# Two conv layers on 384 channels: order of the qkv input's preparation, the first loads against the clearing, and the projection bias folded into the group norm

### Which function is being tuned?

```python
# layer 0
def _L0_conv_ref(x, w_qkv, b_qkv, w_dw, b_dw, w_proj, b_proj, temperature, a1, a2, a3, a4):
    b, c, h, w = x.shape
    qkv = jnp.einsum('bchw,oc->bohw', x, w_qkv) + b_qkv[None, :, None, None]
    hs, ws = (h // DS, w // DS)                       # DS = 2
    qkv = qkv.reshape(b, 3 * c, hs, DS, ws, DS).max(axis=(3, 5))
    qkv = lax.conv_general_dilated(qkv, w_dw, (1, 1), 'SAME', feature_group_count=3 * c, ...)   # 3 x 3
    qkv = qkv + b_dw[None, :, None, None]
    q, k, v = jnp.split(qkv, 3, axis=1)
    ...                                               # 8 heads, q and k made unit vectors over the pixels
    attn = jnp.einsum('bhcn,bhdn->bhcd', q, k) * temperature[None]
    out = _topk_softmax(attn, C // 2) @ v * a1 + ... + _topk_softmax(attn, C * 4 // 5) @ v * a4
    out = jax.nn.gelu(out.reshape(b, c, hs, ws), approximate=False)
    out = jnp.repeat(jnp.repeat(out, DS, axis=2), DS, axis=3)
    return jnp.einsum('bchw,oc->bohw', out, w_proj) + b_proj[None, :, None, None]

# layer 1: 13 x 13 and 3 x 3 depthwise convolutions and the identity, each with a batch norm
def _L1_conv_ref(x, w_large, w_small, ...):
    return _bn(_dwconv(x, w_large, 6), ...) + _bn(_dwconv(x, w_small, 1), ...) + _bn(x, ...)

x = x + _L0_conv_ref(_gn(x), ...)
x = x + _L1_conv_ref(_gn(x), ...)
```

### What was edited?

- In the qkv stage the input of chunk 2 is loaded ahead of the clearing (and not behind it), and normalised before the first unit begins; norms run one chunk further ahead than before: chunk 2t+3 at slots 13 to 15 and chunk 2t+4 at 33 to 35.
- The low halves move from slots 8, 10, 12, 24, 26, 28 to slots 3, 5, 11, 19, 23, 27, the high halves from 5, 6, 7, 21, 22, 23 to 0, 1, 2, 17, 18, 21; the pieces of the Toeplitz bands and the order of v's stores and the loads move with them.
- In the projection stage ScalarE's pass that adds the projection bias in PSUM is gone: VectorE waits for the projection's matmuls themselves. The bias is added once to the channel means in the second group norm, and taken off the mean that the second layer subtracts. The order of the pieces is another, with the projection's matmuls in nine pieces.

```diff
@@ -113,7 +113,7 @@
 
         @block.tensor
         def _(pe):
-            pe.wait_ge(chan_ready, CB)
+            pe.wait_ge(chan_ready, CB if offset is None else CB + 1)
             for o in range(CB):
                 for b in range(CB):
                     ins = nc.tensor.matmul(avg[:, o:o + 1], member[:, b, o * P:(o + 1) * P], chan[:, b, 0:1],
...
@@ -146,6 +146,9 @@
             for b in range(CB):
                 V.bn_aggr(chan[:, b, :], stats[:, b, :, :].rearrange("p n s -> p (n s)")).then_inc(chan_ready, 1)
             dve.wait_ge(chan_ready, CB)
+            if offset is not None:
+                V.tensor_tensor(chan[:, :, 0], chan[:, :, 0], offset[:, :], ALU.add).then_inc(chan_ready, 1)
+                dve.wait_ge(chan_ready, CB + 1)
             dve.wait_ge(avg_done, 1)
 
             chained(V.tensor_copy(mean[:, :], avg[:, 0:CB]))
...
@@ -420,13 +423,13 @@
 
             for b in range(CB):
                 load(1, b)
+            for b in range(CB):
+                load(2, b)
             sp.wait_ge(blank_made, 1)
             for b in range(CB):
                 for lo, n in ((0, TH - 1), (TH - 1 + KL, JR - KL - TH + 1)):
                     sp.dma_start(toep_dram[b * P:(b + 1) * P, :, lo * RUN:(lo + n) * RUN],
                                  blank[:, 0:n * RUN].unsqueeze(1).broadcast_to([P, TW, n * RUN])).then_inc(blank_out, 16)
-            for b in range(CB):
-                load(2, b)
 
             def step(t, par, inner=False):
                 def store(i):
@@ -437,15 +440,18 @@
                     sp.dma_start(vdst[:, i, bass.ds(u * UX, n)], dw[:, ring(up, QK + i), 0:n]).then_inc(v_out[i], 16)
 
                 prev = inner or t >= 1
+                more = inner or 2 * t + 3 < STEPS
                 if prev:
                     store(0)
-                    store(1)
-                if inner or 2 * t + 3 < STEPS:
+                if more:
                     load(t * 2 + 3, 0)
                 if prev:
+                    store(1)
+                if more:
+                    load(t * 2 + 3, 1)
+                if prev:
                     store(2)
-                if inner or 2 * t + 3 < STEPS:
-                    load(t * 2 + 3, 1)
+                if more:
                     load(t * 2 + 3, 2)
                 if inner or 2 * t + 4 < STEPS:
                     for b in range(CB):
@@ -462,9 +468,9 @@
 
         @block.scalar
         def _(act):
-            NORM_AT = {1: (0, 0), 2: (0, 1), 3: (0, 2), 17: (1, 0), 18: (1, 1), 19: (1, 2)}
-            HIGH_AT = {5: (0, 0), 6: (0, 1), 7: (0, 2), 21: (1, 0), 22: (1, 1), 23: (1, 2)}
-            BAND_AT = {s: (n // 6, n % 6) for n, s in enumerate((9, 10, 11, 13, 14, 15, 25, 26, 27, 29, 30, 31))}
+            NORM_AT = {13: (3, 0), 14: (3, 1), 15: (3, 2), 33: (4, 0), 34: (4, 1), 35: (4, 2)}
+            HIGH_AT = {0: (0, 0), 1: (0, 1), 2: (0, 2), 17: (1, 0), 18: (1, 1), 21: (1, 2)}
+            BAND_AT = {s: (n // 6, n % 6) for n, s in enumerate((5, 6, 7, 9, 10, 11, 22, 23, 25, 27, 29, 31))}
 
             def norm(t, b):
 
...
@@ -546,6 +552,8 @@
                 for b in range(CB):
                     norm(h, b)
                     high(h, 0, h, b)
+            for b in range(CB):
+                norm(HALF, b)
             act.wait_ge(zeroed, 4)
             act.wait_ge(pad_made, 1 + 2 * CB)
 
@@ -570,9 +578,9 @@
                         elif o < 0 and live and prev:
                             halo(t - 1, o + QO)
                     if live and s in NORM_AT:
-                        h, b = NORM_AT[s]
-                        if inner or 2 * t + 2 + h < STEPS:
-                            norm(t * 2 + 2 + h, b)
+                        ahead, b = NORM_AT[s]
+                        if inner or 2 * t + ahead < STEPS:
+                            norm(t * 2 + ahead, b)
                     if live and s in HIGH_AT:
                         h, b = HIGH_AT[s]
                         if inner or 2 * t + 2 + h < STEPS:
@@ -607,7 +615,7 @@
         @block.vector
         def _(dve):
             V = nc.vector
-            LOW_AT = {8: (0, 0), 10: (0, 1), 12: (0, 2), 24: (1, 0), 26: (1, 1), 28: (1, 2)}
+            LOW_AT = {3: (0, 0), 5: (0, 1), 11: (0, 2), 19: (1, 0), 23: (1, 1), 27: (1, 2)}
             BEGIN = 6
 
             V.tensor_scalar(sx[:, :], rstd[:, :], SCALE, None, ALU.mult).then_inc(prep, 1)
...
@@ -982,7 +989,8 @@
 
 
 
-        ORDER = ("A0", "A1", "T0", "T1", "A2", "T2", "T3", "T4", "Y0", "T5", "T6", "Y1", "T7", "T8", "Y2", "T9", "T10", "T11")
+        ORDER = ("A0", "T0", "A1", "T1", "A2", "T2", "T3", "Y0", "T4", "Y1", "Y2", "T5", "Y3", "T6", "Y4", "T7",
+                 "Y5", "T8", "Y6", "T9", "Y7", "T10", "Y8", "T11")
 
         @block.scalar
         def _(act):
@@ -1005,12 +1013,7 @@
                             act.wait_ge(proj_done, t * CB)
                         act.wait_ge(att_done, t * CB + n + 1)
                         nc.scalar.activation(ge[:, n, :], abank[n][:, 0:PX], ACT.Gelu).then_inc(gelu_done, 1)
-                    elif kind == "Y" and (inner or t < STEPS):
-                        act.wait_ge(proj_done, t * CB + n + 1)
-                        nc.scalar.activation(ybank[n][:, 0:PX], ybank[n][:, 0:PX], ACT.Identity,
-                                             bias=bp[:, n:n + 1]).then_inc(y_ready, 1)
-
-            act.wait_ge(c_in, 32)
+
             run(act, step)
             for n in range(NRUN):
                 evacuate(STEPS, n)
@@ -1038,7 +1041,7 @@
                         if inner or t >= 1:
                             dve.wait_ge(tr_done, t * NRUN - NRUN + (b + 1) * RPB)
                             dve.wait_ge(st_done, t * CB - CB + b + 1)
-                        dve.wait_ge(y_ready, t * CB + b + 1)
+                        dve.wait_ge(proj_done, t * CB + b + 1)
                         for r in range(2):
 
                             add(par, b, par, r, PAD + r, 1)
@@ -1093,21 +1096,22 @@
                                                    start=k == 0, stop=k == len(need[n]) - 1)
                         ins.then_inc(att_done, 1)
                     elif kind == "Y" and (inner or t < STEPS):
+                        o, b = n // CB, n % CB
                         if n == 0:
                             pe.wait_ge(gelu_done, t * CB + CB)
-                        if inner or t >= 1:
-                            pe.wait_ge(x1_done, t * CB - CB + n + 1)
-                        for b in range(CB):
-                            ins = nc.tensor.matmul(ybank[n][:, 0:PX], wp[:, b, n * P:(n + 1) * P], ge[:, b, :],
-                                                   start=b == 0, stop=b == CB - 1)
-                        ins.then_inc(proj_done, 1)
+                        if b == 0 and (inner or t >= 1):
+                            pe.wait_ge(x1_done, t * CB - CB + o + 1)
+                        ins = nc.tensor.matmul(ybank[o][:, 0:PX], wp[:, b, o * P:(o + 1) * P], ge[:, b, :],
+                                               start=b == 0, stop=b == CB - 1)
+                        if b == CB - 1:
+                            ins.then_inc(proj_done, 1)
 
             run(pe, step)
             for n in range(NRUN):
                 patches(STEPS, STEPS % 2, n)
 
 
-def stage_kernels(nc, kern, scale, shift, mean, rstd, toep_dram, const_dram):
+def stage_kernels(nc, kern, scale, shift, mean, rstd, bp, toep_dram, const_dram):
 
 
     with ExitStack() as ctx:
...
@@ -1177,7 +1181,7 @@
             V.tensor_tensor(parts[1], kern[:, :, mid, :], parts[0], ALU.subtract).then_inc(pad_ready, 1)
             make(dve, 0, V.tensor_copy)
 
-            chained(V.tensor_copy(cst[:, :, 0], mean[:, :]))
+            chained(V.tensor_tensor(cst[:, :, 0], mean[:, :], bp[:, :], ALU.subtract))
             chained(V.tensor_scalar(cst[:, :, 1], rstd[:, :], SCALE, None, ALU.mult))
             chained(V.tensor_tensor(cst[:, :, 2], mean[:, :], shift[:, 0, :], ALU.add))
             chained(V.tensor_tensor(cst[:, :, 2], cst[:, :, 2], shift[:, 1, :], ALU.add))
```

More of the change, by code:

```diff
@@ L84, in address, with group_affine @@
     return elements
-def group_affine(nc, tag, stats, member, mean, rstd, ahead=None):
+def group_affine(nc, tag, stats, member, mean, rstd, ahead=None, offset=None):
     with ExitStack() as ctx:
@@ L868, in _, with project_start @@
             ins.then_inc(turned, 1)
-def project_start(nc, ctx, x3, v_dram, wpT, b_proj):
+def project_start(nc, ctx, x3, v_dram, wpT, b_proj, bp):
     def sb(name, shape, dt=F32):
@@ L882, in project_start @@
     wp = sb("wp", [P, CB, C])
-    bp = sb("bp", [P, CB])
     c_in, zeroed = sem("c_in"), sem("zeroed")
@@ L908, in project_start @@
     start = Shared()
-    start.vb, start.xb, start.x1, start.wp, start.bp = vb, xb, x1, wp, bp
+    start.vb, start.xb, start.x1, start.wp = vb, xb, x1, wp
     start.c_in, start.zeroed, start.v_in, start.x_in = c_in, zeroed, v_in, x_in
@@ L930, in sem @@
             return ctx.enter_context(nc.semaphore(f"pr_{name}"))
```

(11 more changed lines are left out.)

### What did one profiled run look like?

One profiled execution on the slowest core, in us unless ns is written; L12 is line 12 of the kernel. 1 busy time (PEld: TensorE's weight loads), 2 busy tenths in 40 slices (PEclk: granted clock), 3 DMA queues, 4 the chain that ended last, 5 costly groups with the idle time before them and its releaser, 6 DMA issues. The chain is left out here.

```text
span 3156.6 us, 51308 instructions
## 1 busy us (share of the span) xinstructions
PE 2745.8 (87%) x18393; PEld 2009.8 (64%) x18393; DVE 2437.0 (77%) x3335; ACT 1408.2 (45%) x1799; POOL 27.5 (1%) x43
## 2 busy tenths in 40 slices
PE   0049999999999999999965888875999999999998
PEld 0035665665665665665643555544999999999998
DVE  7938899989989989999976888866666666666663
ACT  0024445455545555543223777773444444444442
POOL 0010000000000000000000000000000000000000
PEclk9999999999999999999987999986999999999999
DMA  9961112112112112111005999977999998889986
GB/s 359 415 239 60 47 41 81 55 50 82 54 50 82 54 50 82 54 49 36 16 19 193 324 319 318 327 253 212 279 283 277 281 284 283 280 276 282 283 254 185
DMA packets 231368, 565.73 MB, mean 179 GB/s; under 512 B 30928, under 2 KB 137008, under 8 KB 228144
## 3 DMA queue, kind: packets, MB, share of 16 engines
q1 hardware_dynamic: 213936, 496.89, 49.2%
q10 hardware_dynamic: 17280, 66.85, 5.6%
HBM read 402.95 MB, written 160.73 MB: 179 GB/s over the span
## 5 line engine op out<-in xcount | busy, mean ns | idle before, releaser
L1453 PE MATMUL cv_cb<-cv_hi,cv_toep 128*128 128x288 f16 (+1 forms) x4608 | 910.1, 290 | 31.6 <-DVE cv_lo L1387 29.0
L724 PE MATMUL qk_qb<-qk_xhi,whi 128*128 128x384 f16 x2592 | 847.9, 327 | 75.3 <-DVE qk_pool L631 61.0
L644 DVE SCALAR_TENSOR_TENSOR qk_dw<-qk_pool,qk_wd,qk_dw 128x768 f32<-128x768 f32 (+2 forms) x864 | 836.4, 1008 | 25.1 <-ACT qk_dw L514 25.0
L724 PE MATMUL qk_qb<-qk_xlo,whi 128*128 128x384 f16 x2592 | 847.3, 327 | 0.0
L724 PE MATMUL qk_qb<-qk_xhi,wlo 128*128 128x384 f16 x2592 | 847.0, 327 | 0.0
L1453 PE MATMUL cv_cb<-cv_lo,cv_toep 128*128 128x288 f16 (+1 forms) x2304 | 667.7, 290 | 0.0
L1453 PEld LDWEIGHTS cv_cb<-cv_hi,cv_toep 128*128 128x128 f16 x4608 | 523.1, 114 | 91.3 <-DVE cv_lo L1387 29.1
L631 DVE TENSOR_REDUCE qk_pool<-qk_qb 128x192 f32<-128x768 f32 x432 | 411.5, 953 | 111.0 <-PE qk_qb L724 99.7
L1341 ACT ACTIVATE cv_res<-cv_cb,cv_cst 128x288 f32<-128x288 f32 x384 | 191.8, 501 | 555.5 <-PE cv_cb L1453 555.5
L724 PEld LDWEIGHTS qk_qb<-qk_xhi,whi 128*128 128x128 f16 x2592 | 254.1, 98 | 252.9 <-DVE qk_pool L631 75.4
L1399 DVE COPY cv_rows<-cv_bb 128x512 f32<-128x512 f32 x216 | 145.9, 687 | 323.4 <-PE cv_bb L1434 323.4
(11 more groups left out here) (137 smaller groups left out, 2290.4 us busy)
## 6 DMA issues: line engine op xcount, KB each, us to landing
cv_toep<-toeplitz_scratch SPq DMA_DIRECT2D x384, 384.0 KB, 4.8
patch_scratch<-pr_turned SPq DMA_DIRECT2D x75, 832.0 KB, 7.9
cv_raw<-patch_scratch SPq DMA_DIRECT2D x24, 2600.0 KB, 10.9
st_x<-in_x SPq DMA_DIRECT2D x24, 2304.0 KB, 17.0
qk_xf<-in_x SPq DMA_DIRECT2D x72, 768.0 KB, 4.2
pr_xb<-in_x SPq DMA_DIRECT2D x24, 2304.0 KB, 9.8
out<-cv_rows ACTq DMA_DIRECT2D x72, 768.0 KB, 5.6
pr_vb<-v_scratch SPq DMA_DIRECT2D x24, 576.0 KB, 4.1
```

The lines of the kernel that those rows point to most:

```text
L644: V.scalar_tensor_tensor(acc, pool[:, o, r + y:r + y + n, x:x + PW], wd[:, o, k:k + 1], acc, ALU.mult, ALU.add).then_inc(taps_done, 1)
L724: ins = nc.tensor.matmul(qbank[s % NQB][:, h, 0:2 * W], w[:, b, o * P:(o + 1) * P], x[:, par, j // 2, b, at_row:at_row + 2 * W], start=n = ...
L1453: ins = nc.tensor.matmul(out, toep[:, c % NTOEP, :].rearrange("p (s m v) -> p s v m", s=NS, m=P)[:, s, u * 2 + part], x[:, par, c, u:u + O ...
```

### What were the times without the change?

| | us |
|---|---|
| median of 3 runs | 3161.54 |
| profiled execution, its time | 3158.36 |
| its span in the profile | 3156.6 |
| TensorE busy in the span | 2745.8 (87%) |
| VectorE busy in the span | 2437.0 (77%) |
| ScalarE busy in the span | 1408.2 (45%) |

### What did the forecast say?

It took TensorE and VectorE, nearly balanced, to bound the qkv stage and the DMA engines the projection. Gains of 36 + 20 + 2 = 58 us gave 3161.5 - 58 = 3103.5 us; predicted 3103 us, range 3084 to 3128 us.

### Did it help?

Faster: a run takes 3.0% less time than it did.

The kernel takes 3066.65 us after the change (median of 4 runs, 3064.32 to 3068.1), against 3160.97 us before: a ratio of 0.9702 (95% interval 0.9685 to 0.9718), 94.3 us less.

A forecast was written before the change was run, and what follows sets the result against it.

The forecast's parts named there:

- the price of the bunched low halves: qkv stage: 39.1 us of TensorE's waits for VectorE's maximum, from low halves two slots apart; 36 us expected back.
- The mechanism: qkv stage: three low halves two slots apart among plain slots put VectorE behind, so TensorE waits for a free PSUM pair.
- the start: Start of the qkv stage: TensorE's one wait of 21.9 us, from ScalarE's late first tap; 20 us counted as gained.
- The worry that chunk 3 would now be late: qkv stage: chunk 3, now behind the clearing, is asked for ten slots later, about when the clearing ends.
- the qkv stage as a whole: qkv stage: 36 us gained from the low halves' new slots and 20 us from the start.
- the projection: Projection stage: 2 us gained at head and tail, as DMA engines are busy for 0.99 at 326 GB/s, bytes unchanged.
- the sum: Whole kernel: 36 + 20 + 2 = 58 us off 3161.5 us, giving 3103.5 us.

### Why was the prediction right in its direction and too small in its size?

**The main cause of the 94.3 us.** Two thirds lie in the qkv stage (1429.4 to 1366.9 us) and one third in the projection (430.8 to 401.0 us). In the qkv stage the largest part is where VectorE's low halves stand: with them alone put back two slots apart, the changed kernel took 3107.6 instead of 3066.7 us, its qkv stage 37.8 us more, and TensorE's waiting for VectorE's maximum rose from 5.5 to 38.4 us. (A low half is VectorE's fp16 remainder of the input that the next matmuls need; VectorE makes six in each of the stage's 12 units, beside the 2 x 2 maximum that frees TensorE's PSUM banks. A slot is one such maximum with TensorE's 18 matmuls for it, into one of two pairs of PSUM banks; the Gram passes are TensorE's products of q and k, and a first tap is the first product of the depthwise convolution, which ScalarE makes and VectorE goes on from.) In the projection the main cause is the new order of TensorE's work: alone it took 19.9 us off the kernel before.

**Right: the price of the bunched low halves.** The forecast took the 39.1 us that TensorE waited in short waits and expected 36 us of it back. A unit fell from 117.2 to 113.3 us, 3.9 us in each of the 11 units that prepare a next one, and the edit that bunches the low halves again cost 37.8 us of the stage. The mechanism, VectorE falling behind where low halves come close together, holds too. A low half costs VectorE 1.75 us; in a plain slot VectorE is some 0.2 us faster than TensorE, since its work repeats every 2.73 us when it is behind and TensorE's every 2.92. In two slots it wins back 0.4 us, so three low halves in a row add up. Even in four slots it wins back only 0.8 us; the rest is held by the two PSUM pairs until TensorE's extra work, behind which VectorE has time to spare (2.15 us behind a Gram pass, 0.77 us behind transposes). With low halves four slots apart, at slots in which TensorE has no such work, the kernel took 3077.0 us: 10 us more than with five of six beside it, 30 us less than bunched. Spacing is most of the gain, and the exact coincidence with Gram passes or transposes the smaller part; as four of the six were still only one slot away, how much spacing is worth far from such work is not shown.

**Right: the start, its size in part.** ScalarE stood 38.0 us before a load that was queued behind the clearing of the scratch, and TensorE lost 21.9 us by it; 20 us were forecast as gained. The worry that chunk 3 would now be late came true without a cost: ScalarE waited 10.6 us for it, in time that TensorE didn't need it. What the forecast did not see is that the two parts of the qkv change are tied. With the load of chunk 2 alone put back behind the clearing the changed kernel took 3100.3 us, 33.7 us more, since the first low half now stands at slot 3, three slots ahead of the first tap at which VectorE used to stop: TensorE's one wait grew to 29.9 us. In the kernel before, issuing the six clearing transfers kept SyncE busy for 31.11 us, so that the load was issued only at 220.0 us, 14.6 us before ScalarE could go on. The Trainium skill, DMA: Bandwidth & Descriptors, Queues, rings and completion order, says that each DMA engine takes a ring's descriptors in order; by that rule a load asked for behind the clearing comes behind the clearing's descriptors, and the trace agrees, with ScalarE's wait of 37.9 us. How much of the wait is the issuing and how much the ring was not parted.

**Too small: the qkv stage as a whole.** 36 and 20 us were forecast and the stage gave 62.5 us, 6.5 more. The forecast priced a wait at the idle time that the profile books for it. TensorE's waits for the maximum fell by 55.5 us, as good as forecast, but its busy time for the same matmuls fell too, from 1368.7 to 1360.0 us, and with the low halves bunched again it was back at 1366.6 us. The granted clock is not the reason: from 400 to 1200 us it was 1.00 in the kernel before and in the changed one, and a recorded matmul took 775.3 / 4981 = 0.1557 us of busy time before and 795.9 / 5140 = 0.1548 us after. So each of some 45 short waits cost more than it was booked at, about 0.15 us (6.6 us over the 42 waits that the bunching adds); why is not shown, and as the ends of matmuls are modelled in the profile, part of the idle time may stand there as busy.

**Wrong: the projection.** The forecast gave it 2 us, because the DMA engines were busy for 0.99 of the time at 326 GB/s and the bytes stayed the same. This step failed: the projection gave 29.8 us, and that is 28 of the 36 us by which the sum was short. After the change the same engines showed a share of 1.04 and 349 GB/s, and, more to the point, in the kernel before with only one of three input blocks loaded the share fell to 0.72 and the time stayed at 3159.0 us (3159.3 before), with TensorE's waits for a transpose bank at 29.5 us in 300 us in both. The Trainium skill, Perfetto Trace Analysis, Identifying the Most-Contended Engine, warns of just this: with 16 DMA engines occupancy is misleading. By that rule the share is no proof of a bound, and these runs agree, with a share of 0.72 in place of 0.99 beside an unchanged time.

**What set the projection's pace instead** was TensorE together with its hand-over of transposes to ScalarE. The transposes go through two PSUM banks, and the old order had two or three runs of transposes back to back; at the third TensorE waited for ScalarE's copy: 29.5 us in a stretch of 300 us, or 1.7 us in each step of 16.9 us. With the matmuls of the projection cut into nine pieces and put between the runs, the wait fell to 14.7 us and the kernel took 3139.4 us, 19.9 us less; with the bias pass gone as well it fell to 6.7 us, and TensorE was busy for 97.4 of 100 us. The bias pass alone, taken out of the old order, gave nothing (3158.1 against 3160.5 us, ratio 0.9995, 0.9985 to 1.0005): ScalarE then only waited longer for transposes, 63.7 us instead of 9.4. So the order is the main part, and taking the bias pass away adds to it only once the order is right: 8.5 to 13.5 us by the profiles (414.5 us of projection with the order alone, 401.0 to 406.0 with both), 5 to 10 us if the order's share is taken as the 19.9 us of its median.

**A sign that was in the profile.** Before the change no engine of the projection stage was named as waiting for a DMA; the long waits were TensorE and ScalarE for each other, and VectorE for ScalarE. That the DMA engines have come nearer to being a bound shows as such a wait after the change: ScalarE waits 38.6 us in 300 us for the store of the patches to free its buffer. What remains of the projection is near three bounds at once (TensorE, VectorE at 91 of 100 us, and the store), and its length moved between 401 and 406 us in four kernels that have it unchanged; that the one causes the other is a guess. Whether TensorE or the store is now the first of them was not tried.

### What carries over to other kernels?

A busy share of the DMA engines near 1 is no proof of a bound: look for an engine that waits for a transfer, and if none does, as here, take bytes away and see whether the time moves. Where two engines hand over through two banks, count the consecutive jobs that need the same hand-over; spread them among other work of the producer, and extra work of the consumer among the slots in which the producer is long. Work taken off an engine can be worth nothing while that engine waits on another's order (ScalarE's bias pass here) and something after the order is mended, so measure the parts together as well as alone.

### What was not expected of the hardware?

The mean busy share of the 16 DMA engines in the trace isn't limited to 1, and a share near it says little of how much more they could move: 0.99 stood for 326 GB/s in the kernel before and 1.04 for 349 GB/s after, on the same transfers. With fewer bytes in the same time it fell to 0.72 at 226 GB/s. On other transfers, the loads of the first 160 us of the kernel before, a lower share went with more bytes:

```profile
0.00:160.00 160.00, 0.00 (x0) 0.00 (x0) 138.68 (x237) 6.32 (x6) 5.91 (x13) 1.00 0.96 382
```

Short waits of TensorE cost more than the idle time that the profile books for them: with 45 of them instead of 3 in the qkv stage its busy time for the same matmuls was 1366.6 instead of 1360.0 us.
